# One transformer layer: attention terms turned once and placed through DRAM, and a new order of the attention steps

**Profile.** The page is one execution under the profiler, slowest core; times in us unless marked ns, Lnnn a source line. Parts: engine busy times, 40 slices in busy tenths (PEclk is TensorE's granted clock), DMA queues, the critical chain, the costliest instruction groups (busy, mean ns, idle before and its releaser), DMA issues.

```text
span 962.6 us, 18240 instructions
## 1 busy us (share of the span) xinstructions
PE 869.7 (90%) x5601; PEld 478.6 (50%) x5602; DVE 622.8 (65%) x1271; ACT 511.2 (53%) x1222; POOL 527.5 (55%) x712
## 2 busy tenths in 40 slices
PE   5799766798989987989999999989999999999997
PEld 2366443333343432468878887753444344443344
DVE  2688936788856776755555555546688857978422
ACT  3444251255666564634445444447666677666662
POOL 2033339958979316056666666528886887830000
PEclk9899985799999999999999999989999999999998
DMA  7001002000000001037787786945552452520011
GB/s 208 1 11 39 25 4 66 1 1 2 1 2 1 2 1 50 1 106 241 218 242 227 230 244 182 126 106 72 73 72 33 58 73 31 72 34 1 9 37 45
DMA packets 55932, 70.93 MB, mean 74 GB/s; under 512 B 11552, under 2 KB 47392, under 8 KB 55840
## 3 DMA queue, kind: packets, MB, share of 16 engines
q0 software_dynamic: 19968, 31.47, 18.4%
q1 hardware_dynamic: 18976, 21.53, 7.4%
q10 hardware_dynamic: 16896, 16.78, 5.2%
HBM read 48.53 MB, written 21.23 MB: 72 GB/s over the span
## 4 chain that ended last, share of the span: by engine, by line
PE 43%; issue 40%; DVE 7%; ACT 3%; DMA 3%; SPq 2%; DVEq 1%; ACTq 0%
PE bank L1126 9%; PE bank L1111 7%; PE vector_banks L1091 6%; PE vector_banks L1191 5%; PE vector_banks L982 4%; PE vector_banks L1001 4%; DVE mpart L896 4%; PE bank L1001 2%; PE bank L1204 2%; DMA xn_all<-wexp 2%; PE vector_banks L1146 2%; ACT turned L571 2%; PE bank L982 2%; SPq L414 1%; PE bank L1017 1%
## 5 line engine op out<-in xcount | busy, mean ns | idle before, releaser
L660 ACT ACTIVATE probs<-bank 128x512 f32<-128x512 f32 (+3 forms) x640 | 313.4, 536 | 226.6 <-PE bank L1114 104.8
L896 DVE TENSOR_REDUCE mpart<-vector_banks 128x2 f32<-128x1024 f32 (+3 forms) x320 | 327.0, 1062 | 98.2 <-PE vector_banks L1091 60.4
L1111 PE MATMUL bank<-turned 99*128 99x512 bf16 (+3 forms) x640 | 208.9, 358 | 16.2 <-ACT probs L660 8.5
L1091 PE MATMUL vector_banks<-turned 96*128 96x512 bf16 (+3 forms) x640 | 185.9, 362 | 16.9 <-DVE mpart L896 12.9
L539 POOL DMA_INDIRECT turned<-normed_rows,tok_i x128 | 125.5, 981 | 96.0 <-PE vector_banks L982 79.1
L554 POOL DMA_INDIRECT res<-expert_rows,slot_i x96 | 148.5, 1547 | 41.3 <-issue 29.9
L1126 PE MATMUL bank<-probs,V 128*32 128x512 f32 (+3 forms) x1280 | 152.9, 548 | 1.7 <-ACT probs L660 1.3
L1111 PEld LDWEIGHTS bank<-turned 99*128 99x128 bf16 x640 | 58.9, 98 | 183.5 <-ACT probs L660 111.9
L1191 PE MATMUL vector_banks<-xn_all,probs 128*128 x512 | 135.4, 387 | 4.6 <-issue 2.0
L1191 PEld LDWEIGHTS vector_banks<-xn_all,probs 128*128 128x128 f32 x512 | 87.1, 190 | 17.3 <-issue 9.2
L571 ACT ACTIVATE probs<-bank 128x128 f32<-128x128 f32 (+1 forms) x256 | 83.9, 330 | 18.1 <-PE bank L1204 4.3
(11 more groups left out here) (154 smaller groups left out, 1001.9 us busy)
## 6 DMA issues: line engine op xcount, KB each, us to landing
expert_rows<-probs ACTq DMA_DIRECT2D x32, 512.0 KB
xn_all<-wexp SPq DMA_DIRECT2D x32, 384.0 KB
normed_rows<-xn_all SPq DMA_DIRECT2D x4, 512.0 KB, 3.2
turned<-normed_rows,tok_i POOLq DMA_INDIRECT x128
out<-res SPq DMA_DIRECT2D x16, 128.0 KB, 1.7
res<-x SPq DMA_DIRECT2D x1, 1536.0 KB, 9.4
res<-expert_rows,slot_i POOLq DMA_INDIRECT x96
probs<-wqkvT SPq DMA_DIRECT2D x1, 768.0 KB, 5.3
```

What stands on the lines that cost most here:

```text
L660: A(PT[v // 2 % 4][:, v % 2, 0:width], bank[A_BANK[step][0]][:, 0:width], ACT.Exp).then_inc(s["scalar_bank_read"], 1)
L896: V.tensor_reduce(mpart[:, t % TPC, 2 * j:2 * j + 2, p], ring[:, :, 0:w], AX.X, ALU.max).then_inc(s["vector_bank_read"], 1)
L1091: last = mm(ring[:, h, 0:w], q_turned(slice(0, KQ), 2 * j + h, t * P, P), k_turned(par, slice(0, KQ), 2 * j + h, p * CH, w), start=True, s ...
L1111: last = mm(ring[:, 0:CH - off], k_turned(parity(g), slice(0, KM), h, kb * P, P), q_turned(slice(0, KM), h, c * CH + off, CH - off), start ...
```

**Old kernel.**

| what | value |
|---|---|
| time before, median of 3 | 957.71 us (954.71 to 959.66) |
| profiled execution, its own time | 964.53 us |
| its span | 962.6 us |
| mean granted TensorE clock | 0.963 |
| busy: TensorE, VectorE | 869.7 us (90%), 622.8 us (65%) |
| busy: ScalarE, GpSimd | 511.2 us (53%), 527.5 us (55%) |
| GpSimd cast of 128x512 to bf16 (L485, with smaller forms) | 686 ns each |
| exponential of 128x512 (L660), ScalarE | x640, 536 ns each |
| reduction of a strip (L896), VectorE | x320, 1062 ns each |

**Reference program.**

```python
def attention(xn, Wqkv, Wout):
    q, k, v = heads(xn @ Wqkv.T)                       # 16 heads of 16
    q = q * cos + rotate_half(q) * sin
    k = k * cos + rotate_half(k) * sin
    scores = einsum('bhqd,bhkd->bhqk', q, k) * 16 ** -0.5
    scores = where(key > query, -inf, scores)
    return merge(softmax(scores) @ v) @ Wout.T

def ffn(xn):
    w, idx = gate(xn)                                  # 4 of 8 groups, then the best 6 experts
    y = sum over the 6 experts of w * ((silu(xn @ w11[e].T) * (xn @ w33[e].T)) @ w22[e].T)
    return y + (silu(xn @ sw1.T) * (xn @ sw3.T)) @ sw2.T

xn = layernorm(x)
out = x + attention(xn, Wqkv, Wout) + ffn(xn)
```

**Modification.** The terms of all four groups are now made in the projection stage. GpSimd splits each tile's q and k (512 channels) once into three bf16 parts, TensorE turns them with 12 transposes for each tile into banks of 128x768, ScalarE copies these into `staged`, and the sync engine's queue stores them, 24 DMAs for each quarter of the tokens, into a DRAM tensor in which each group's 96 rows stand in their order. Each group's q and k are loaded from there into `turned` by DMA, a chunk at a time. The turning steps `q`, `k` and `prep` leave the attention order. The last quarter's routing and the search for the slots, which ran ahead of attention, become small pieces between attention's first steps, and attention starts when the last tile's rope and projection are read. `pv` follows its scores by two key blocks instead of one, with six buffers of probabilities (each a pair of heads) instead of four.

```diff
-TOKENS_FROM, TOKENS_TO = 7, 48
+TOKENS_FROM, TOKENS_TO = 8, 50
 EXPERTS_AT = (1, NCH - 1)
...
-HALF = NT // 2
+SPLIT = 3
+SLOT_TERM = ((0, 0, 1, 1, 0, 2), (0, 1, 0, 1, 2, 0))
+COLS = 2 * D // P
+STORES = 2 * TERMS * 2
...
-            scores += turns(g, c)
             scores += strips(g, c)
-            if c == 1 and g + 1 < NG:
-                scores.append(("prep", g + 1, 0))
-        if g + 1 < NG:
-            scores.append(("prep", g + 1, 1))
...
     ends = projections(range(ready))
     end_goals = [(0, 0), (4 * PROJECT_FROM, 0), (4 * (len(key_blocks) - 1), len(ends))]
 
-    order = [step for c in range(NCH) for step in turns(0, c)]
+    chain = [("route", i) for i in range(ROUTE_PIECES)]
+    chain += [("counts",), ("slots", 0), ("ranks",)] + [("slots", i) for i in range(1, 7)]
+    chain += [("owner",)] + [("slots", i) for i in range(7, SLOT_PIECES)]
+    order = []
+    for step in strips(0, 0):
+        order += [step, chain.pop(0)]
     opening = len(order)
-    order += strips(0, 0) + [("mc", 0, 0), ("mt", 0, 0)]
+    order += [("mc", 0, 0), ("mt", 0, 0)]
...
                     later.append((at + 4, ("mt", *step[1:3])))
             fill[2] = upto
+        for _ in range(2):
+            if chain:
+                order.append(chain.pop(0))
         for when, step in [x for x in later if x[0] <= at]:
             order.append(step)
...
-    pending = None
+    pending = []
     for g, c, kb in key_blocks:
         if (g, c, kb) == (*EXPERTS_AT, 0):
-            values(pending)
+            for block in pending:
+                values(block)
             order.append(later.pop()[1])
-            pending = None
+            pending = []
             before = len(order)
         order.append(("st", g, c, kb, 0))
         some()
         order.append(("st", g, c, kb, 1))
         some()
-        if pending:
-            values(pending)
+        if len(pending) == 2:
+            values(pending.pop(0))
         order.append(("st", g, c, kb, 2))
         some()
         order.append(("st", g, c, kb, 3))
         some()
-        pending = (g, c, kb)
+        pending.append((g, c, kb))
     some(True)
-    assert not later
-    order += [("pv", *pending), ("oe", *pending[:2]), ("ot", *pending[:2])]
+    assert not later and not chain
+    order += [("pv", *block) for block in pending] + [("oe", *pending[-1][:2]), ("ot", *pending[-1][:2])]
...
-    return step[0] in ("st", "q") or step[0] == "k" and step[1] == 0
...
+    return step[0] in ("mx", "mt", "ot", "oT", "oM")
...
+    term_rows = nc.dram_tensor("term_rows", [2, H, TERMS, DH, T], BF16, kind="Internal").ap()
...
-        cat = [sb("cat_q", [P, NT, HG, KQ], BF16), sb("cat_k", [P, NT, HG, KM], BF16)]
-        rem = sb("rem", [P, HALF, HG, DH])
...
+        def term_bank(t, kind):
+
+            at = 7 if kind else {NT - 2: 5, NT - 1: 4}.get(t, 0)
+            return bank[at][:, 0:SPLIT * P].bitcast(BF16).rearrange("p (n a w) -> p n a w", a=2, w=P)
...
-        PT = [probs[:, i * 2 * CH:(i + 1) * 2 * CH].rearrange("p (h q) -> p h q", q=CH) for i in range(4)]
+        more_probs = first_words[:, 0:2 * 2 * CH]
+        PT = [half[:, i * 2 * CH:(i + 1) * 2 * CH].rearrange("p (h q) -> p h q", q=CH)
+              for half, i in ((probs, 0), (probs, 1), (probs, 2), (probs, 3), (more_probs, 0), (more_probs, 1))]
...
+            def load_terms(kind, g, c):
+
+                at, arrived = (0, q_in[c]) if kind == 0 else ((1 + parity(g)) * HG * T, k_in[parity(g)][c])
+                sp.dma_start(QK[0:KQ, at:at + HG * T].rearrange("p (h q) -> p h q", q=T)[:, :, c * CH:(c + 1) * CH],
+                             term_rows[kind, g * HG:(g + 1) * HG, :, :, c * CH:(c + 1) * CH].rearrange("h s d t -> (s d) h t")
+                             ).then_inc(arrived, 16)
...
+            def used(g, c):
+
+                sp.wait_ge(s["scalar_bank_full"], A_AT["st", g, c, TPC * (c + 1) - 1, HG - 1] + 1)
...
-                sp.wait_ge(s["routed"], quarter + 1)
-                sp.dma_start(rows[:, :, D:XW], wgt[:, quarter * QT4:(quarter + 1) * QT4, :]).then_inc(s["weights_stored"], 16)
+                if quarter:
+                    store_weights(quarter - 1)
+                sp.wait_ge(s["terms_read"], 2 * QT4 * (quarter + 1))
+                for kind in range(2):
+                    for place, n in enumerate(SLOT_TERM[kind]):
+                        for half in range(2):
+                            sp.dma_start(term_rows[kind, half * H // 2:(half + 1) * H // 2, place, :, quarter * CH:(quarter + 1) * CH],
+                                         staged[quarter % 2][:, n, 2 * kind + half, :]).then_inc(s["terms_stored"], 16)
+                sp.wait_ge(s["terms_stored"], 16 * STORES * (quarter + 1))
+                for kind in range(2):
+                    load_terms(kind, 0, quarter)
...
+            sp.wait_ge(s["shared_added"], NT)
+            for c in range(NCH):
+                load_terms(1, 1, c)
+            sp.wait_ge(s["ones_made"], 1)
+            sp.dma_start(QK[KQ:KM, 2 * HG * T:3 * HG * T], QK[KQ:KM, HG * T:2 * HG * T]).then_inc(s["ones_in"], 16)
+            store_weights(3)
...
+            for c in range(NCH):
+                used(0, c)
+                load_terms(0, 1, c)
+            for c in range(NCH):
+                load_terms(1, 2, c)
+            for c in range(NCH - 1):
+                used(1, c)
+                load_terms(0, 2, c)
             with sp.Fori(1, E // NB) as i:
                 for b in range(NB):
                     load(NB * i + b, b)
+            used(1, NCH - 1)
+            load_terms(0, 2, NCH - 1)
+            for c in range(NCH):
+                load_terms(1, 3, c)
+            for c in range(NCH):
+                used(2, c)
+                load_terms(0, 3, c)
...
-            def prepare(g, tiles, signal=True):
-                left = rem[:, 0:tiles.stop - tiles.start, :, :]
-                for c, (his, mids, lo) in zip(range(2), places):
-                    src = qk_all[:, tiles, bass.ds(g * GW + c * D, GW)].rearrange("p t (h d) -> p t h d", d=DH)
...
-                    for n in his:
-                        gp.tensor_copy(part(n), src)
-                    gp.drain()
-                    gp.tensor_tensor(left, src, part(his[0]), ALU.subtract)
-                    gp.drain()
-                    for n in mids:
-                        gp.tensor_copy(part(n), left)
-                    gp.drain()
-                    last = gp.tensor_tensor(part(lo), left, part(mids[0]), ALU.subtract)
-                    gp.drain()
...
+            gp.memset(QK[KQ:KM, HG * T:2 * HG * T], 1.0).then_inc(s["ones_made"], 1)
+            gp.drain()
+            for t in range(NT):
+                b = t % 2
+                gp.wait_ge(s["qk_ready"], t + 1)
+                if t >= 2:
+                    gp.wait_ge(s["terms_turned"], 2 * (t - 1))
+                gp.tensor_copy(split[b][:, 0, :], qk[b][:, :])
+                gp.drain()
+                gp.tensor_tensor(left[:, :], qk[b][:, :], split[b][:, 0, :], ALU.subtract)
+                gp.drain()
+                gp.tensor_copy(split[b][:, 1, :], left[:, :])
+                gp.drain()
+                gp.tensor_tensor(split[b][:, 2, :], left[:, :], split[b][:, 1, :], ALU.subtract).then_inc(s["terms_made"], 1)
+                gp.drain()
 
...
+            def terms_turned(t, kind):
+                act.wait_ge(s["terms_turned"], 2 * t + (1 if kind else 2))
+                if t >= 2 * QT4:
+                    act.wait_ge(s["terms_stored"], 16 * STORES * (t // QT4 - 1))
+                copy(staged[t // QT4 % 2][:, :, 2 * kind:2 * kind + 2, t % QT4 * P:(t % QT4 + 1) * P],
+                     term_bank(t, kind)).then_inc(s["terms_read"], 1)
...
+                if t >= 2:
+                    terms_turned(t - 2, 1)
+                    terms_turned(t - 2, 0)
...
                 return pvs, score_steps
 
...
+                if t >= 2:
+                    dve.wait_ge(s["terms_made"], t - 1)
+                dve.drain()
+                V.tensor_tensor(qk[b][:, :], rope_c[:, :], rope_s[:, :], ALU.add).then_inc(s["qk_ready"], 1)
...
-            V.tensor_scalar(ends_row[0:1, :], ends[0:1, :], 1.0 / P, 1.0, ALU.mult, ALU.add).then_inc(s["plan_ready"], 1)
+
+            def find_slots():
+
+                dve.wait_ge(s["counted"], 1)
+                V.tensor_scalar(cnt[:, :], gu_bank[:, 0:E], float(P - 1), None, ALU.add).then_inc(s["counts_read"], 1)
+                dve.drain()
+                yield
...
+                yield
+                dve.wait_ge(s["owner_psum"], 1)
+                V.tensor_copy(owner_row[0:1, :], gu_bank[0:1, 256:256 + P]).then_inc(s["owner_row_ready"], 1)
+                dve.drain()
+                V.tensor_scalar(ends_row[0:1, :], ends[0:1, :], 1.0 / P, 1.0, ALU.mult, ALU.add).then_inc(s["plan_ready"], 1)
+
+            slot_steps = find_slots()
...
-                    elif step[0] == "k" and n is not None:
```

(159 more changed lines are left out.)

127 lines of the change are left out of this document (60 added, 67 removed).

**Predicted.** It took the 32.8 us gap before attention and, in attention, TensorE (busy 57.4 of 60 us) to bound the kernel. Terms: -25 - 5 - 15 + 16 - 4 = -33 us, so 925 us, between 902 and 946.

**Outcome.** Change in run time: -4.5%.

| kernel | median us | lowest to highest |
|---|---|---|
| before | 957.79 | 954.71 to 959.66 |
| changed | 912.7 | 911.95 to 919.81 |

The ratio is 0.9549, with a 95% interval from 0.9495 to 0.9602. Timed again later on another chip, the change took 909.4 us against 953.2 us, a ratio of 0.9538 (0.9514 to 0.9561), so 43.8 us less.

The account below looks back on a forecast made before the run.

Parts of the forecast that it names:

- the term for the turning steps: Attention, groups 1 to 3: 384 transposes (23 us of TensorE) and 24 ScalarE copies leave; 15 us of this counted as saved.
- the later `pv`: Attention: `pv` following later gains little, as TensorE waited 4.7 us for exponentials ahead of the scores in 240 us; 4 us saved.
- the gap before attention: Between last rope (112.6 us) and routing plan's end (145.4 us): 32.8 us goes, 8 us come back, net 25 us saved.
- the clock behind it: The 20 us at half clock behind the gap should see full clock, since TensorE no longer idles there; 5 us saved.
- The projection stage: TensorE, busy all 40 of 40 us there, pays 12 us for transposes; with copies and a GpSimd wait, 16 us added.

**Why the prediction had the direction right and the gain too small.**

The forecast was 925 us, 33 us less than before; measured were 912.7 us, 45.1 us less, and 43.8 us less when both were timed again. The direction was right and the time lay within the range, but the closeness of the sum is partly luck: the term for the turning steps was less than half of its true size and that for the later `pv` less than half, while the gap before attention and the clock behind it, 30 us together in the forecast, show 12 us in the run that undid the mixing of the routing into attention's first steps.

**Main cause of the outcome.** The turning steps of groups 1 to 3 left the attention order. With these steps, their 384 transposes and their 48 copies put back into the changed kernel, the kernel took 947.4 us against 909.4 us: 38 us of the 43.8 us hang on them. A turning step is an entry of the static list at which TensorE transposes a bank of q or k terms and ScalarE or VectorE copies it out.

**The mis-sized term.** The forecast counted 15 us for these steps, less than the 23 us of their transposes, and gave no reason for the 15. It named TensorE's transposes and ScalarE's 24 copies, but neither VectorE's 24 copies nor the places of the steps in the list. The runs split the 38 us otherwise:

- About 19 us are the places in the static list. With the steps listed at their old places but empty, the kernel took 928.7 us. A step that isn't a strip took a strip's place in the even dealing of strips (the scores whose maxima VectorE reduces) over key blocks, so before the change 31 of 160 blocks had none, 13 more than the 18 at the end where no strips are left, and 54 had three. A full strip holds VectorE for 1.22 us, and three are 3.7 us, more than the block's share of the time (the last stage, 297.3 us, has 96 blocks, so at most 3.1 us each); beside a block with none VectorE stands idle, and the list doesn't let it catch up. Now 121 blocks have just two. That the places cost is shown by the run; that it is by their unevenness is read from its trace, which has strips five and six in a row, and in which TensorE stood idle for a chunk's maxima for 7.4 us in 8 times behind the experts, against 0.9 us in the changed kernel, since no strips were listed behind the chunk's last one to cover that step. What each of the two is worth wasn't tried.
- About 19 us are the work put back. With one transpose in each bank instead of 8 the kernel took 938.0 us, 9 us less than with all; with copies of 16 instead of 1024 columns it took 945.6 us, 2 us less; without the wait of each chunk's first strip for the copies 944.2 us, 3 us less. The last two are within the spread of the runs. That leaves some 5 us, perhaps for the passing of 48 more banks through the two rings; no run shows it alone. The two halves are what was added in this order, not costs of their own: behind the experts TensorE was idle for 24.9 us with the places empty and for 19.4 us with the work in them, so the work fills part of the idle time that the places open.

The Trainium skill, "Perfetto Trace Analysis", section "Optimization Strategy", advises to mix stretches of a kernel in which different engines are the limit. This case agrees and shows how fine the mixing has to be: strips and the turned scores were mixed before too, and dealing the strips out without other entries in their places was worth 19 us.

**The later pv.** The forecast took 4 us for letting `pv` follow its scores by two key blocks, from TensorE's idle time of 4.7 us before the scores' matmuls in 240 us. With `pv` one block behind and four buffers the kernel took 919.5 us, about 10 us more, with an interval of the ratio from 0.9572 to 0.9692 against 0.9514 to 0.9561 for the change; of the 10 us, 2.5 us lie, by the two profiles, ahead of the first strip, where the code is the same. The sign is sure, the size isn't. The forecast left out the weight loads, which in the kernel before stood idle behind the exponentials much longer than the matmuls did (total us, times, longest):

```profile
PEld bank L1111 <- ACT probs L660: 111.9, 178, 3.6
PEld bank L1126 <- ACT probs L660: 30.6, 81, 0.8
```

But these rows don't price it either. Their sum is 142.5 us before, 164.7 us in the faster changed kernel and 172.2 us in that kernel with `pv` one block behind. Which wait carries the gain stays open.

**The gap before attention.** The forecast had 32.8 us gone and 8 us given back, 25 us net. From the last rope's sum to the first strip the traces have 32.9 us before and 5.2 us after. With the routing and slots put ahead of the strips again the first strip came 18 us later but the kernel took only 12 us more, so giving back was foreseen rightly in kind. Mixing is thus worth 12 us. The copies of group 0's turned banks, 12.9 us of the gap in the chain before, went with the steps and not with the mixing; no run puts them back, so how far the 25 us were too many stays open.

**The clock behind the gap.** The forecast gave 5 us to a stretch of 20 us at half clock that should run at full clock. From 150 to 170 us the granted clock went from 0.50, the lower of its two levels (1.2 GHz), to 0.77, but from 125 to 150 us it was 0.80 and from 170 to 200 us 0.81, where before it was 0.84 and 0.82. TensorE was still busy only 13.9 of 20 us there, while VectorE, with both strips and slots to do, was busy for 16.0. With the routing and slots ahead of the strips again the clock in this stretch was 0.50 again, so the 12 us of the mixing hold the clock's part. Full clock didn't come, so the 5 us were too many, if anything; no run prices this alone.

**The projection stage.** The forecast charged 16 us. The last rope came 15.1 us later (128.2 against 113.1 us), but only half of that for the reasons given, 12 us of transposes and 4 us of copies and waits in the loop over the tiles. From the first to the last transpose of a token tile the stage grew by 7.5 us (91.9 to 99.4 us) in this profile, and by up to 11.6 us in others of the same stage, so part of this work was hidden. Another 6.2 us lie ahead of it: the first transpose ran at 15.4 us instead of 9.2 us, because a VectorE `tensor_scalar` of 128x4 elements took 6.41 us beside a GpSimd memset of 3x8192 bf16, and 0.17 us without it. That row was open to the forecast in the diff alone: the memset was new, and it stands ahead of the first tile. What its removal would give was tried in one way only, with VectorE making the ones, which began too late to be done before x was there (911.4 us, no gain).

**How the terms add.** Undone one at a time, the turning steps are 38 us, the later `pv` 10 us and the mixing with its clock 12 us, 60 us together; less the 15 us by which the last rope came later, that is 45 us, against 43.8 us measured. The forecast had 15, 4 and 30 us and 16 us against them: 29 us too few in the first two, by this count some 18 us too many in the third. The closeness of the 45 us is partly luck too, as the intervals of the two smaller ones are some 5 us either way, and neither the copies of group 0 nor GpSimd's splits in attention were put back by any run.

**What to carry to other kernels.**

Where a static list paces two streams of work for different engines, count how many items of the one stand beside each item of the other. Entries that are not of the paced kind (turning, loading, preparing) must not take a share of the pace; here that alone cost 19 us. When taking steps out of such a list, put back the empty steps as an experiment: it shows in one run what the places alone cost, though work put into them may fill part of the idle time that they open. Look above all behind the last item of a batch: if nothing of the next batch is listed there, the serial step that closes the batch stands uncovered. And a long memset on GpSimd is not free beside a VectorE chain that the whole kernel waits for.

**What the runs showed of the hardware.**

A VectorE `tensor_scalar` of 128x4 float32 elements in SBUF took 6.41 us while GpSimd wrote 3x8192 bf16 for 6.92 us, and ended when that ended, at 14.16 against 14.13 us. Two `tensor_tensor` operations of the same size just before it, at 7.27 and 7.51 us, ran in 0.16 us with the memset under way by its recorded start of 7.21 us (spans on GpSimd are rough). The Trainium skill, "SBUF — State Buffer", section "Who interferes with whom", has this rule: `tensor_scalar` in a two-port mode contends with GpSimd for a port pair that is locked for a whole instruction, while a two-input operation contends only with GpSimd's reads. The trace agrees on both kinds.

The memset of 3x8192 bf16 took 6.92 us on GpSimd and 6.88 us on VectorE, 0.84 us for each 1000 elements of a partition. GpSimd's memset of 128x2048 float32 in the same kernel took 1.80 us, 0.88 us for each 1000. So the few partitions and the short type saved next to nothing.

The 384 KB loads of terms, in pieces of 1 KB, landed in 4.7 us in the median, and the 32 loads and 96 stores of the terms raised what DMA moved from 70.93 to 96.11 MB without the experts' stage getting longer (222.0 to 221.3 us).
